# Mixer: second half of the softplus on ScalarE spread over steps 26 and 27 in place of 25 and 26

### What does this kernel compute?

```python
xp = u @ x_proj_w
delta = jax.nn.softplus(xp[..., :DT_RANK] @ dt_proj_w + dt_proj_b)
Bm = xp[..., DT_RANK:DT_RANK + N_STATE]
Cm = xp[..., DT_RANK + N_STATE:]
dA = jnp.exp(delta[..., None] * A)
dBu = delta[..., None] * Bm[:, :, None, :] * u[..., None]
def step(h, inp):
    dA_t, dBu_t, C_t = inp
    h = dA_t * h + dBu_t
    y = jnp.einsum('bdn,bn->bd', h, C_t)
    return (h, y)
```

### What was edited?

In the slots of ScalarE the second half of the softplus (r = 1) is laid out anew. Before, step 25 held its Exp, after the Ln and the last Identity of the first half, and step 26 held its Identity (+1), Ln and Identity (-1). Now step 26 holds its Exp and Identity (+1), and step 27 its Ln and Identity (-1). The first half, and all the other engines' programs, stay as they are.

```diff
-                for r in {23: (0,), 24: (0,), 25: (0, 1), 26: (1,)}.get(i, ()):
+                for r in {23: (0,), 24: (0,), 25: (0,), 26: (1,), 27: (1,)}.get(i, ()):
...
-                    if (r, i) in ((0, 23), (1, 25)):
+                    if (r, i) in ((0, 23), (1, 26)):
                         act.wait_ge(pp_read, use(w, f"DT{2 * r + 1}") + 1)
                         act.activation(absz[:, part], absz[:, part], ACT.Exp, scale=-1.0).then_inc(a_sp, 1)
                     if (r, i) in ((0, 24), (1, 26)):
                         act.wait_ge(a_sp, at + 1)
                         act.activation(wpart, absz[:, part], ACT.Identity, bias=1.0).then_inc(a_sp, 1)
-                    if (r, i) in ((0, 25), (1, 26)):
+                    if (r, i) in ((0, 25), (1, 27)):
                         act.wait_ge(a_sp, at + 2)
```

### Where does the old version spend its time?

The page is one execution under the profiler, slowest core; times in us unless marked ns, Lnnn a source line. Parts: engine busy times, 40 slices in busy tenths (PEclk is TensorE's granted clock), DMA queues, the critical chain, the costliest instruction groups (busy, mean ns, idle before and its releaser), DMA issues. The chain is left out here.

```text
span 4457.9 us, 58961 instructions
## 1 busy us (share of the span) xinstructions
PE 3620.6 (81%) x17806; PEld 2202.0 (49%) x17806; DVE 2921.4 (66%) x3620; ACT 1968.1 (44%) x3772; POOL 2562.8 (57%) x2035
## 2 busy tenths in 40 slices
PE   4788787777888787775799948999999994598990
PEld 2344443333444443332778834666666664465660
DVE  1989899899989999897566655666566645200112
ACT  4666666566665666562145422333333343211120
POOL 4777777777777777774277724343444423721226
PEclk7999999899999999899599969999999995699995
DMA  2000000000000000000311130000000012444556
GB/s 69 15 23 23 20 16 18 23 14 23 23 23 23 20 11 23 10 3 26 91 36 43 44 103 10 25 24 24 27 24 24 24 31 88 151 147 128 145 147 151
DMA packets 167114, 210.85 MB, mean 47 GB/s; under 512 B 15472, under 2 KB 151344, under 8 KB 166640
## 3 DMA queue, kind: packets, MB, share of 16 engines
q1 hardware_dynamic: 153424, 171.00, 12.7%
q0 software_dynamic: 12288, 33.57, 3.2%
q10 hardware_dynamic: 1184, 3.58, 0.2%
HBM read 137.52 MB, written 70.58 MB: 47 GB/s over the span
## 5 line engine op out<-in xcount | busy, mean ns | idle before, releaser
L340 POOL TENSOR_TENSOR m_dbu<-m_du,m_bs 128x904 f32<-128x904 f32 x512 | 1083.1, 2126 | 284.0 <-DVE m_hs L552 278.6
L552 DVE TENSOR_TENSOR_SCAN m_hs<-m_da,m_dbu 128x904 f32<-128x904 f32 x512 | 1041.8, 2035 | 80.8 <-ACT m_da L484 65.1
L674 PE MATMUL m_py<-m_hs,idf 128*128 128x452 f32 x2048 | 947.8, 588 | 1.2 <-DVE m_hs L565 1.2
L484 ACT ACTIVATE m_da<-m_delta,m_nega 128x448 f32<-128x448 f32 x1024 | 605.1, 627 | 213.9 <-DVE m_hs L552 203.0
L565 DVE TENSOR_TENSOR m_hs<-m_hs,m_pc 128x904 f32<-128x904 f32 x512 | 560.9, 1095 | 62.9 <-PE m_pc L665 48.0
L674 PEld LDWEIGHTS m_py<-m_hs,idf 128*128 128x128 f32 x2048 | 422.6, 207 | 260.1 <-issue 238.3
L1470 POOL TENSOR_TENSOR ga_pr<-ga_pr,ga_rec 113x1808 f32<-113x1808 f32 x64 | 205.4, 3209 | 567.5 <-DVE ga_rec L1545 567.5
L665 PE MATMUL m_pc<-m_bc,m_sel 96*128 96x452 bf16 x512 | 195.6, 382 | 268.8 <-DVE m_hs L565 268.7
L2123 DVE COPY ex_ans<-ex_pd 128x512 f32<-128x512 f32 x32 | 22.1, 692 | 464.5 <-PE ex_pd L2176 464.5
L1541 DVE TENSOR_REDUCE ga_tot<-ga_pr 113x16 f32<-113x1808 f32 x64 | 130.3, 2036 | 295.1 <-ACT ga_pr L1486 295.1
L1493 ACT ACTIVATE ga_prt<-ga_ptr 113x452 f32<-113x452 f32 x256 | 140.1, 547 | 337.3 <-PE ga_ptr L1623 333.2
(11 more groups left out here) (267 smaller groups left out, 6727.7 us busy)
## 6 DMA issues: line engine op xcount, KB each, us to landing
e_wi<-in_ewi SPq DMA_DIRECT2D x16, 1024.0 KB, 5.1
e_wo<-in_ewo SPq DMA_DIRECT2D x16, 1024.0 KB, 7.7
m_patches<-in_patches SPq DMA_DIRECT2D x16, 768.0 KB, 5.9
places<-ga_zero SPq DMA_DIRECT2D x64, 128.0 KB, 1.7
ex_tok<-places SPq DMA_DIRECT2D x16, 512.0 KB, 8.8
answers<-ex_ans SPq DMA_DIRECT2D x16, 512.0 KB, 9.6
h<-m_fresh SPq DMA_DIRECT2D x16, 448.0 KB
m_h<-h SPq DMA_DIRECT2D x16, 448.0 KB
```

Of the source, the lines that this page charges most:

```text
L340: pool.tensor_tensor(dbu[i % 4][:], du[b][:, 2 * jp:2 * jp + 2].rearrange("p j s t -> p j (s t)"), bs[:, n, :].unsqueeze(1).to_broadcast([ ...
L484: ins = act.activation(da[i % 2][:, j * C:(j + 1) * C].rearrange("p (s t) -> p s t", s=QUAD)[:, :, 1:T], delta[b][:, 2 * jp + j, :, 1:T], ...
L552: dve.tensor_tensor_scan(cell[:].rearrange("p j c -> p (j c)"), da[i % 2][:, 0:2 * C], dbu[i % 4][:].rearrange("p j c -> p (j c)"), 0.0, A ...
L674: ins = pe.matmul(py[:, j, 0:C], idf[:, :], hs[i % 4][:, j, :], start=(n == 0), stop=(n == NS - 1))
```

### What were the times without the change?

| | |
|---|---|
| time, median of 3 | 4448.4 us (4441.99 to 4450.51) |
| the profiled execution's own time | 4459.62 us |
| its span | 4457.9 us |
| DVE busy over the span | 2921.4 us (66%) |
| ACT busy over the span | 1968.1 us (44%) |
| DVE busy, 1000 to 1260 us | 236.93 of 260 us |
| PE busy, same stretch | 210.37 of 260 us |
| POOL busy, same stretch | 200.31 of 260 us |
| ACT busy, same stretch | 162.40 of 260 us |

### What did the forecast say?

VectorE was taken to set the pace, standing still twice in steps 26 and 27 of each quad. 15 quads x 1.9 us = 28 us, from 4448.4 to 4420 us, range 4411 to 4435.

### Faster or slower?

About level: a run takes 0.32% less time than it did.

The changed kernel takes 4431.52 us (median of 6 runs, 4426.08 to 4443.28) against 4447.48 us before (6 runs, 4441.99 to 4453.89): a ratio of 0.9968, with a 95% interval of 0.9954 to 0.9982, so 8 to 20 us less. The profiled execution took 4443.28 us, its span is 4441.6 us. Single runs of one kernel differ here by 12 to 17 us, about as much as the change is worth, so what follows leans on the traces for where the time went and on the series of runs for how much it is. Both profiled executions took 12 us more than the median of their kernel, and their spans differ by 16.3 us, as the medians do.

A forecast was written before the change was run, and what follows sets the result against it.

The forecast's parts named there:

- The product's wait: VectorE's product in step 27 waits for its row of C; forecast to shrink from 2.49 us to about 1.45 us.
- The feared late row of B: Step 27: row of B later than thought, its wait giving the 1.9 us back; towards 4475 us, chance of slower 0.03.
- the first half's addition: Softplus addition that the shifted work might make take 2.88 us in place of about 1.1, in the slower case.

### Why was the prediction right in direction and too large in size?

The forecast was 4420 us, 28 us less. The kernel got faster by 16 us, to 4431.52 us: it saved 26.7 us where it was forecast to, and lost about half of that again in later steps, in which TensorE ran at 1.2 GHz.

**The main cause of the gain.** The prediction said that the row of C for step 27 comes late because TensorE makes it behind a row of B, which waits for ScalarE's second copy out of the shared PSUM tile, which stands behind four operations of the softplus. That holds. With the Ln and last Identity alone moved behind the copy, the kernel took 4427.37 us against 4449.07; with the Exp alone moved, 4447.33 us, no change. Of the whole change, steps 26 and 27 lost 26.7 us in the mixer (12.7 and 14.0), against a forecast of 28. Per quad the forecast was 1.9 us, and 14 quads lost 1.90 us each. The fifteenth, the last that prepares another quad, lost 0.03 us: it has no transposed input to copy, and so nothing that held its row of C back.

**Its two parts.** The scan of step 27 was to start 0.85 us sooner; step 26 lost 0.85 us in each of the 14 quads. The product's wait was to shrink from 2.49 to 1.45 us and shrank to 0.95. The rows of B and C ahead of it ran in 0.36 and 0.35 us at 2.4 GHz, where they had taken 0.56 and 0.58 us at 1.2 GHz before; from the end of the copy to the end of the row of C it took 0.61 us in place of 0.99. That extra was paid out again: the subtraction of VectorE behind the product (L530) took 1.55 us in place of 1.09. It now falls into GpSimd's pair of products, which ran until 1079.26 in that quad, and ended 0.94 us after them. Neither term was in the sum, and that the two nearly cancel, so that 1.9 us a quad came out as forecast, is luck. The Trainium skill, in SBUF — State Buffer, section "SBUF: two separate sides", says that a VectorE operation with two SBUF inputs and a GpSimd operation that reads SBUF take turns on one pair of ports, the later one waiting for the other's end. The trace agrees with that: in the changed kernel 27 of the 32 executions of L530 began during an operation of GpSimd, and each ended 0.95 to 0.96 us after it, where one alone takes 1.09 us.

**The moved work.** Ln and Identity were to fit into the 1.80 us in which ScalarE had been idle ahead of its copy of a row of B in step 27. They did: the copy had no idle time before it, and the scan of step 28 started as soon as VectorE was free. The feared late row of B did not come about, and the first half's addition stayed at 1.10 us. Step 29 grew by 2.3 us over all quads, which was not in the sum.

**The step that failed** is the silent one: that what steps 26 and 27 save stays saved to the end, as everything behind them only moves up. Steps 2 and 3 of the next quads gave back 13.7 us of the 26.7, about half of what was saved. At the start of every second quad TensorE is idle (for 2.5 to 4.2 us before the change, for 3.5 to 4.5 us after it) and falls from 2.4 to 1.2 GHz, before the change and after it. After the change the granted clock stayed down for 10.2 us in 5 of 15 quads, into steps 2 and 3, where TensorE makes two rows of B, a row of C and the sums in every step. The sums took 3.22 us in place of 1.68, the row of C came up to 1.3 us late, and step 3 took 4.71 to 4.85 us in place of 3.08. Before the change no spell that began within 8 us behind a quad's first scan was longer than 3.4 us, and step 3 took 3.08 or 3.09 us in every quad. When ten matmuls that change no result were put into this idle stretch of the changed kernel, it took 4406.88 us, and steps 2 and 3 gave back only 0.9 us; the engines' work stands in the same order there, and step 3 was long only in the two quads in which the clock was down for 10.2 us all the same. In the traces of all eight kernels, step 3 took 4.49 us or more in exactly the 16 of 120 quads in which a spell of 6.8 or 10.2 us began within 6 us behind the first scan. So the time given back in steps 2 and 3 was given back to TensorE's clock. With the same ten in the kernel before, it took 4434.81 us; between these two the change is worth 28 us, with wide bounds (some 17 to 52 us by the ratios).

The Trainium skill, in TensorE: Matmul & The Clock Gate, section "What's actually happening", says that TensorE's clock is set by how busy TensorE has been of late, half rate after idleness. The trace agrees, with a granted clock that fell to 0.50 in an idle stretch of 3.48 us.

**What stays open** is why the spell lasts 10.2 us in some quads of the changed kernel and 3.4 us before. I took it that the kernel before is spared because its clock drops once already around step 31. With that earlier drop filled away by 14 added matmuls of zeros in the kernel before, and an idle stretch of 4.2 to 4.5 us at the start of every second quad, the spell was still 3.4 us there and step 3 stayed at 3.08 us. What the length does go with is the moment at which the clock falls. In the profiled executions of all eight kernels, the 11 spells that began 2.5 to 3.5 us behind a quad's first scan lasted 10.2 us, the 35 that began 3.8 to 5.2 us behind it 3.4 us, the 5 that began 5.3 to 5.8 us behind it 6.8 us, and the 12 that began 6.1 to 6.6 us behind it 3.4 us. In 5 quads of the changed kernel the clock fell 2.6 to 3.4 us behind the scan, in the kernel before never less than 4.1 us behind it. No run moved that moment alone, so that it decides the length is likely and not shown, and what lies behind it isn't known. Nor is it shown where in the kernel before the added matmuls brought their 13 us, in either place: the profiled mixers are 0.0 and 3.6 us shorter.

### What carries over to other kernels?

Where several users pass through one buffer, the engine that empties it sets the pace of all behind it: count the operations that stand ahead of its copy in its own program, and move those that nobody waits for behind it. Moving one of them only as far as the other side of the scan's decays, still ahead of the copy, was worth nothing here. And a saving on one engine is not kept by itself: look at the places where TensorE falls idle further on, and read the granted clock there before and after, as a row that arrives with no time to spare at 2.4 GHz is late at 1.2.

### What did the runs show of the hardware that was not expected?

The spells at 1.2 GHz that began within 8 us behind the first scan of a quad were 3.4, 6.8 or 10.2 us long. An idle stretch of TensorE of 3.9 to 4.5 us was followed by one of 3.4 us in the kernel before, with or without the zeros, and a stretch of 3.5 to 4.5 us by one of 10.2 us in the changed kernel. When the clock fell went with how long it stayed down: at 2.5 to 3.5 us behind the first scan 10.2 us, 11 times of 11, at 3.8 to 5.2 us behind it 3.4 us, 35 times of 35. Ten added matmuls of 0.2 us each at the start of every quad made the changed kernel of 4432 us faster by 25 us, though they compute nothing new; in the kernel before they brought 13 us.
